# Key and value loads in fifteen pieces, and the second pair's input strips between the first steps

## The diff under test

The keys and values of an image are loaded in fifteen DMAs in place of five: each of the five is cut along the regions into strips 0 to 2, 3 and 4, 5 and 6. In the loop they are issued over 26 steps (offsets `KV_AT`: 0, 1, 3, 5, 7, 8, 10, ..., 25) in place of one in every second step of ten; those of image 0 start at step 68 in place of 70, those of image 1 at step 2 of the next pair in place of 6, and may go on past step 18 of it. The routing loads come at steps 68 and 4. For pair 0 the first image's pieces are issued ahead of the first step, cut by cut, as soon as the strips of a cut are in DRAM. The seven input strips of pair 1 are no longer loaded and quantized ahead of the first step, but at steps 1, 5, 9, ... of pair 0.

```diff
 X_AT, X_EVERY = 62, 5
+XF_AT, XF_EVERY = 1, 4
 ROUTE_AT = 62
-A_LOAD, B_LOAD = 70, 6
+ROUTE_A, ROUTE_B = 68, 4
+A_LOAD, B_LOAD = 68, 2
 QK_DMAS, V_DMAS = 3, 4
-KV_DMAS = 5
+KV_CUTS = ((0, 3), (3, 5), (5, 7))
+KV_PARTS = [(n, cut) for cut in KV_CUTS for n in range(5)]
+KV_DMAS = len(KV_PARTS)
+KV_AT = [25 * i // (KV_DMAS - 1) for i in range(KV_DMAS)]
...
-def x_item(h):
+def x_item(p, h, pairs):
 
-    return [(k, h - X_AT - X_EVERY * k) for k in range(NW) if 0 <= h - X_AT - X_EVERY * k <= 3]
+    ahead = [(p + 2, k, h - X_AT - X_EVERY * k) for k in range(NW) if p + 2 < pairs]
+    first = [(1, k, h - XF_AT - XF_EVERY * k) for k in range(NW) if p == 0]
+    return [(q, k, off) for q, k, off in ahead + first if 0 <= off <= 3]
...
-        def keys_values(eng, q, i, n):
+        def keys_values(eng, q, i, part):
 
+            n, (s0, s1) = part
             if n < 3:
-                src = qk_d[bass.ds(q, 1), i, C:2 * C, n // 2, :].rearrange("o (g c) n -> (o c) g n", g=NG)
-                dst = ks[i][n:NP3:3].rearrange("p g r t -> p g (r t)").bitcast(F32)
+                src = qk_d[bass.ds(q, 1), i, C:2 * C, n // 2, ST * s0:ST * s1].rearrange("o (g c) n -> (o c) g n", g=NG)
+                dst = ks[i][n:NP3:3, :, NW * s0:NW * s1].rearrange("p g r t -> p g (r t)").bitcast(F32)
             else:
-                src = v_d[bass.ds(q, 1), i].rearrange("o t r n -> (o t) (r n)")
-                dst = vs[i][64 * (n - 3):64 * (n - 3) + 64].rearrange("p r n -> p (r n)")
+                src = v_d[bass.ds(q, 1), i, :, NW * s0:NW * s1].rearrange("o t r n -> (o t) (r n)")
+                dst = vs[i][64 * (n - 3):64 * (n - 3) + 64, NW * s0:NW * s1].rearrange("p r n -> p (r n)")
             eng.dma_start(dst, src).then_inc(kv_loaded[i], 16)
...
-                if 0 <= h - A_LOAD < 2 * KV_DMAS and (h - A_LOAD) % 2 == 0:
-                    keys_values(eng, p + 1, 0, (h - A_LOAD) // 2)
+                if h - A_LOAD in KV_AT:
+                    keys_values(eng, p + 1, 0, KV_PARTS[KV_AT.index(h - A_LOAD)])
             local = h if kind == "lead" else h - STEPS
+            if local == B_LOAD and kind == "loop":
+                gathered(eng, p, STEPS)
             if local >= 0 and kind != "last":
-                if local == B_LOAD and kind != "lead":
-                    gathered(eng, p, STEPS)
-                if 0 <= local - B_LOAD < 2 * KV_DMAS and (local - B_LOAD) % 2 == 0:
-                    keys_values(eng, p if kind == "lead" else p + 1, 1, (local - B_LOAD) // 2)
-
-        def first_loads(eng):
-
-            staged_all(eng, 0)
-            queries(eng, 0, 0, [(g, h) for g in range(NG) for h in range(HG)])
-            for n in range(KV_DMAS):
-                keys_values(eng, 0, 0, n)
+                if local - B_LOAD in KV_AT:
+                    keys_values(eng, p if kind == "lead" else p + 1, 1, KV_PARTS[KV_AT.index(local - B_LOAD)])
+            elif h < R and h - B_LOAD in KV_AT:
+                keys_values(eng, p, 1, KV_PARTS[KV_AT.index(h - B_LOAD)])
+
+        def first_loads(eng, h):
+
+            for cut in KV_CUTS:
+                if h == min(P_AT + P_EVERY * cut[1] + 4, A_LOAD - 1):
+                    staged(eng, 0, cut[1])
+                    if cut[0] == 0:
+                        queries(eng, 0, 0, [(g, h) for g in range(NG) for h in range(HG)])
+                    for n in range(5):
+                        keys_values(eng, 0, 0, (n, cut))
...
             def before():                                   # SyncE
                 for k in range(NW):
                     load_x(0, k)
                 for h in range(P_AT, A_LOAD):
                     stage(0, h)
-                for k in range(NW):
-                    load_x(1, k)
                 route(0, 0)
...
             def before():                                   # GpSimd
-                for q in range(2):
-                    for k in range(NW):
-                        for off in (2, 3):
-                            quantize(q * NW + k, NW if q and k == 0 else None, None, k, off)
-                pool.wait_ge(S["xq_done"], 1 + 2 * NW)
+                for k in range(NW):
+                    for off in (2, 3):
+                        quantize(k, None, None, k, off)
+                pool.wait_ge(S["xq_done"], 1 + NW)
...
             def before():                                   # ScalarE
                 for h in range(P_AT, A_LOAD):
                     strip_ahead(0, h)
-                for k in range(NW):
-                    magnitude(NW + k)
-                first_loads(act)
+                    first_loads(act, h)
```

More of the change, by code:

```diff
@@ L259, in loads, with staged @@
                 if h == A_LOAD:
-                    staged_all(eng, p + 1)
+                    staged(eng, p + 1, NW)
                     gathered(eng, p, R)
-                if 0 <= h - A_LOAD < 2 * KV_DMAS and (h - A_LOAD) % 2 == 0:
-                    keys_values(eng, p + 1, 0, (h - A_LOAD) // 2)
+                if h - A_LOAD in KV_AT:
+                    keys_values(eng, p + 1, 0, KV_PARTS[KV_AT.index(h - A_LOAD)])
             local = h if kind == "lead" else h - STEPS
+            if local == B_LOAD and kind == "loop":
+                gathered(eng, p, STEPS)
             if local >= 0 and kind != "last":
-                if local == B_LOAD and kind != "lead":
-                    gathered(eng, p, STEPS)
-                if 0 <= local - B_LOAD < 2 * KV_DMAS and (local - B_LOAD) % 2 == 0:
-                    keys_values(eng, p if kind == "lead" else p + 1, 1, (local - B_LOAD) // 2)
-        def first_loads(eng):
-            staged_all(eng, 0)
-            queries(eng, 0, 0, [(g, h) for g in range(NG) for h in range(HG)])
-            for n in range(KV_DMAS):
-                keys_values(eng, 0, 0, n)
-        def staged_all(eng, q):
-            eng.wait_ge(S["qk_staged"], (q + 1) * (16 * QK_DMAS * NW))
+                if local - B_LOAD in KV_AT:
[10 more added lines that the diff above has]
+                        keys_values(eng, 0, 0, (n, cut))
+        def staged(eng, q, strips):
+            eng.wait_ge(S["qk_staged"], (q * NW + strips) * (16 * QK_DMAS))
             settled(eng)
-            eng.wait_ge(S["v_staged"], (q + 1) * (16 * V_DMAS * NW))
+            eng.wait_ge(S["v_staged"], (q * NW + strips) * (16 * V_DMAS))
             settled(eng)
@@ L372, in step @@
                     stage(p + 1, h)
-                    if h == A_LOAD - 2:
+                    if h == ROUTE_A:
                         gathered(sp, p, R)
                         route(p + 1, 0)
-                    for k, off in x_item(h):
-                        if off == 0:
-                            next_x(p, k)
+                for q, k, off in x_item(p, h, PAIRS):
+                    if off == 0:
+                        load_x(q, k)
                 local = h if kind == "lead" else h - STEPS
@@ L381, in step @@
                     q = p if kind == "lead" else p + 1
-                    if local == B_LOAD - 2:
+                    if local == ROUTE_B:
                         if kind != "lead":
@@ L396, in step @@
                             sp.dma_start(out[bass.ds(p, 1), :, s:s + 1].rearrange("o p s n -> (o p) (s n)"), ot[:, s % 2]).then_inc(out_stored[s % 2], 16)
[L398 to L402, removed]
             def before():
@@ L531, in step @@
             def step(p, h, kind):
[L533 to L540, removed]
+                for q, k, off in x_item(p, h - 1, PAIRS):
+                    if off == 2:
+                        pool.wait_ge(S["xq_ready"], q * NW + k + 1)
+                        settled(pool)
+                    if off == 3:
+                        pool.wait_ge(S["xq_done"], 1 + q * NW + k + 1)
+                        settled(pool)
                 if live(h + AHEAD, kind):
@@ L546, in step @@
                     fetch(p, h + AHEAD + 1)
-                if kind == "loop":
-                    for k, off in x_item(h):
-                        quantize((p + 2) * NW + k, (p + 2) * NW if k == 0 else None, p * STEPS + h + 1, k, off)
+                for q, k, off in x_item(p, h, PAIRS):
+                    quantize(q * NW + k, q * NW if k == 0 else None, p * STEPS + h + 1, k, off)
             def before():
@@ L820, in step @@
                     strip_ahead(p + 1, h)
-                    for k, off in x_item(h):
-                        if off == 2:
-                            magnitude((p + 2) * NW + k)
+                for q, k, off in x_item(p, h, PAIRS):
+                    if off == 2:
+                        magnitude(q * NW + k)
                 if kind != "lead":
```

## The program it belongs to

```python
def reference(x, ...):
    x = conv3x3(round(min(1, abs(x)) * 7) / 7, sign(W) * mean(abs(W))) + b
    x = x + bilevel_routing_attn(layernorm(x, ln1_g, ln1_b), wqkv, bqkv, wo, bo)
    return x + mlp(layernorm(x, ln2_g, ln2_b), w1, bm1, w2, bm2)

def bilevel_routing_attn(x, wqkv, bqkv, wo, bo):
    q, k, v = split(x @ wqkv + bqkv)
    qr, kr, vr = to_regions(q), to_regions(k), to_regions(v)      # B, 49, 64, 64
    _, idx = top_k(einsum('brc,bsc->brs', qr.mean(2), kr.mean(2)), 4)
    kg, vg = kr[idx], vr[idx]                                     # B, 49, 4 * 64, 64
    attn = softmax(einsum('brqhd,brkhd->brhqk', qh, kh) * scale)  # 8 heads of 8
    return einsum('brhqk,brkhd->brqhd', attn, vh) @ wo + bo
```

## Where the time went without the edit

| | before |
|---|---|
| median of 3 runs | 5325.53 us |
| the profiled execution, its own time | 5347.15 us |
| its span in the trace | 5345.3 us |
| TensorE matmul busy | 4539.0 us, 85% |
| VectorE busy | 3450.0 us, 65% |
| ScalarE busy | 3255.1 us, 61% |
| GpSimd busy | 2752.0 us, 51% |
| mean granted TensorE clock | 0.939 of full |
| chain that ended last | TensorE 51%, DMA 16%, ScalarE 9%, VectorE 7% |
| of that, DMA `max_d<-tr` | 11% |

### Its profile

How to read it: one execution, slowest core, us unless ns; L and a number is a source line. 1 busy time by engine, 2 the same in 40 slices (tenths; PEclk the granted TensorE clock), 3 DMA queues, 4 the chain that set the end, 5 groups by cost and what they waited for, 6 DMA issues and landing times.

```text
span 5345.3 us, 207378 instructions
## 1 busy us (share of the span) xinstructions
PE 4539.0 (85%) x68754; PEld 3141.5 (59%) x68754; DVE 3450.0 (65%) x7969; ACT 3255.1 (61%) x6282; POOL 2752.0 (51%) x9656
## 2 busy tenths in 40 slices
PE   2388888988889898888988889898888988889888
PEld 1165565655656565665656656565665656666564
DVE  2266666766667666666766767566666766667675
ACT  1156656666665766656665665656666575666656
POOL 1245555554555645555564555545555464555563
PEclk9589999999999999999999999999999999999999
DMA  1334343333423343343333433343343333334311
GB/s 55 97 96 107 78 109 83 101 88 93 110 72 107 83 106 98 87 113 75 98 86 95 113 79 104 78 105 95 85 120 73 107 80 102 102 78 112 85 36 33
DMA packets 626836, 484.61 MB, mean 91 GB/s; under 512 B 483792, under 2 KB 613968, under 8 KB 615536
## 3 DMA queue, kind: packets, MB, share of 16 engines
q10 hardware_dynamic: 335360, 205.62, 17.3%
q1 hardware_dynamic: 290416, 265.73, 16.9%
HBM read 262.38 MB, written 208.73 MB: 88 GB/s over the span
## 4 chain that ended last, share of the span: by engine, by line
PE 51%; DMA 16%; ACT 9%; DVE 7%; issue 6%; DVEq 4%; ACTq 3%; SPq 2%; POOL 2%; POOLq 0%
PE ps L988 11%; DMA max_d<-tr 11%; PE ps L1002 8%; PE ps L1019 8%; PE ps L881 4%; PE ps L938 4%; DMA xin<-in_x 4%; DVEq L223 3%; ACTq L237 3%; DVE mx L724 3%; ACT hid L813 3%; PE ps L901 2%; ACT pt L832 2%; ACT L199 2%; PE ps L974 2%
## 5 line engine op out<-in xcount | busy, mean ns | idle before, releaser
L724 DVE TENSOR_REDUCE mx<-ps 128x4 f32<-128x1024 f32 x1568 | 1921.1, 1225 | 1482.2 <-PE ps L988 1134.3
L832 ACT ACTIVATE pt<-ps 128x512 f32<-128x512 f32 x3136 | 1692.4, 592 | 758.7 <-PE ps L1002 722.9
L506 POOL COPY vg<-vs 64x64 f32 x6272 | 1528.6, 244 | 786.2 <-POOL kg L490 585.8
L490 POOL CAST kg<-ks 96x128 fp32r x3136 | 855.4, 297 | 1309.7 <-PE ps L1002 986.8
L988 PE MATMUL ps<-kg,qm 96*128 96x256 f32 x6272 | 1312.6, 333 | 243.9 <-DVE mx L724 132.6
L988 PEld LDWEIGHTS ps<-kg,qm 96*128 96x128 f32 x6272 | 924.0, 197 | 881.0 <-issue 756.0
L1002 PE MATMUL ps<-qm,kg 97*128 97x256 f32 x6272 | 1096.7, 297 | 198.0 <-ACT pt L832 141.7
L1002 PEld LDWEIGHTS ps<-qm,kg 97*128 97x128 f32 x6272 | 909.9, 199 | 264.0 <-issue 152.9
L1019 PE MATMUL ps<-pt,vg 128*32 128x64 f32 x50176 | 1064.5, 227 | 0.0
L1019 PEld LDWEIGHTS ps<-pt,vg 128*32 128x32 f32 x50176 | 804.9, 113 | 220.1 <-issue 23.7
L643 DVE CAST kg<-ks 96x128 fp32r x3136 | 637.0, 246 | 97.1 <-issue 93.7
(11 more groups left out here) (109 smaller groups left out, 3864.5 us busy)
## 6 DMA issues: line engine op xcount, KB each, us to landing
qk_d<-stg SPq DMA_DIRECT2D x224, 448.0 KB
qm<-qk_d ACTq DMA_DIRECT2D x1792, 42.0 KB
ks<-qk_d ACTq DMA_DIRECT2D x96, 784.0 KB, 6.3
vs<-v_d ACTq DMA_DIRECT2D x64, 784.0 KB, 7.3
xin<-in_x SPq DMA_DIRECT2D x119, 224.0 KB, 2.9
xi_d<-xi SPq DMA_DIRECT2D x112, 224.0 KB
qk_d<-stg SPq DMA_DIRECT2D x112, 224.0 KB
max_d<-tr SPq DMA_DIRECT2D x1568, 2.0 KB
```

The costliest lines, as they stand in the source:

```text
L490: j = pool.tensor_copy(kg[slot][0:NP3, :, 2 + k, :], ks[place(m)[0]][0:NP3, :, bass.ds(region, 1), :].rearrange("p g o t -> p g (o t)"))
L506: j = pool.tensor_copy(dst.rearrange("p j (e x) -> p j e x", e=2)[:, :, :, 0:HD], vs[place(m)[0]][rows, bass.ds(region, 1), :].rearrange(" ...
L724: v.tensor_reduce(mx[h % 2][:].rearrange("p (g j e) -> p g j e", g=2, j=2)[:, :, :, 0], ps[:, 0:2, :].rearrange("p g (j k) -> p g j k", j= ...
L832: act.activation(pt[m % 2][:, c], ps[:, 2 + c, :], ACT.Exp, scale=float(HD) ** -0.5).then_inc(S["pt_ready"], 1)
```

## On the chip

New time over old: 0.9734, so faster.

The kernel with the change takes 5186.89 us, the median of 4 runs (5179.03 to 5195.27 us); the kernel before took 5326.55 us in the same comparison (4 runs, 5316.54 to 5348.36 us). The ratio is 0.9734, with a 95% interval of 0.9712 to 0.9755: 140 us faster. The profiled execution took 5179.03 us with a span of 5177.2 us, against 5345.3 us of before. Both profiled executions lie at or near an end of their ranges, so the 168 us between the spans are more than the 140 us between the medians.

What follows compares the result with a forecast made beforehand. The prediction took a lead-in, then 1568 steps with TensorE busy nine tenths of the time. 5325.5 - 39 (lead-in) - 130 (hop wait) + 40 (issues) gave about 5196 us, between 5090 and 5285; faster by over 1% had 0.84.

Steps and rivals of the forecast that it cites:

- 55 us from the start of the first step: Lead-in: pair 1's strips and the load of all keys and values leave the path; first step near 190 us, 55 us earlier.
- 39 us in sum: Lead-in: the 55 us earlier start, less about 6 us and about 10 us of costs, leaves 39 us gained.
- The last landing: Lead-in: after the last cut's five issues (3 us), its landing was estimated at 9 us before the first step.
- the 6 us for issues in ScalarE's strip chain: Lead-in cost: the earlier cuts put issues and a wait into ScalarE's strip chain, about 6 us.
- The 10 us for the strips of pair 1 among the first steps: Cost in pair 0: seven strips share the first steps with the gathers on GpSimd, about 10 us.
- 90 us forecast: Loop in sum: 130 us gained from the wait for the maxima, less 40 us for ScalarE's added issues.
- 130 us off the time: Loop: of VectorE's 347.3 us wait for the 2 KB hop, 130 us were counted as gained.
- TensorE is the next limit: Loop: TensorE limits next and its strip work keeps some idle time, so only 130 of 347.3 us count.
- Pieces of a third let hops through sooner: Loop: hops of 2 KB, waiting behind 784 KB loads, pass sooner with pieces of a third; basis of the 130 us.
- its strongest opposite case: Loop: hops wait nearly as long behind a third, in three times as many places; loop loses 100 us, 5390 us; slower 0.04.
- The clock: Loop: TensorE's clock is 0.89 and 0.94 where loads run, full between them; no us were assigned to it.
- 40 us of 186 counted: Loop cost: 310 added issues at 0.60 us are 186 us of ScalarE's time, of which 40 us reach the path.

## Looking back

### Why the time came out near the forecast, and which step of it failed

**The main cause.** The kernel became 2.66% faster (140 us), a good quarter of it in the lead-in and the rest in the loop, where the key and value loads hold up the 2 KB transfer of the maxima less than before. What frees it is the direction of the cut, by which the contiguous runs become short. With fifteen pieces at the steps of the change, but cut by partitions so that the runs keep 12.5 KB, the kernel took 5360 us, 1.0025 of before; cut along the regions, with runs of 5.4 and 3.6 KB, 0.9734. VectorE's wait for the maxima was 311.4 us in the one and 105.4 us in the other. With ten pieces the two cuts gave 0.9957 and 0.9818. Neither small issues (the fifteen pieces by partitions) nor spreading (five whole loads over 26 steps, 1.0082) brings it. The same short runs issued three at a time at the old steps cut the wait as well, from 330 to 123 us, though the bytes that stand in the queue are those of a whole load; but of the loop's 2.0% they brought only 0.7%. The time needed both, short runs and pieces that lie apart.

**How a hop is held.** A hop is the transfer of one step's maxima. The loads are issued by ScalarE and the maxima by SyncE, on two queues (q10 and q1 of the profile). From a hop's issue to its last packet the median was 1.26 us without a load beside it, 4.31 us beside a load in the kernel before, 2.25 us with fifteen pieces by partitions and 1.75 us with the change. Before, 60 of a load's 64 runs started in the median while a hop waited. The Trainium skill ("DMA: Bandwidth & Descriptors", "Queues, rings and completion order") says that each DMA engine takes turns between the queues that have work for it, and leaves one only at the end of a packet, typically of 9 to 17 descriptors. The trace agrees as far as a hop did not get in behind one run of 12.5 KB (0.86 us), but waited 3 us longer than without a load; no record here names the engine of a packet, so no run shows the turns themselves.

**The lead-in: right in sum.** The forecast took 55 us from the start of the first step and gave back 16, 39 us in sum. The first scores began at 195.8 in place of 246.7 us, 51 us earlier, and with the new lead-in alone, the loop's loads left as before, the kernel was 0.70% faster, 37 us (27 to 48). Its terms were of another size, and in part offset each other. The last landing was put at 9 us and took 4.95 us, against 17.91 us before. Of the costs, the 6 us for issues in ScalarE's strip chain showed as expected: its last strip ended its projections 7 us later (177.9 against 170.8 us). The 10 us for the strips of pair 1 among the first steps were 3.9 us with the new lead-in alone (pair 0 took 313.9 us, against 310.0 us before) and 3.0 us with the whole change, in which steps 14 to 42 took 93.9 in place of 84.5 us and the earlier ones less. So most of the 14 us between the 51 us at the first step and the 37 us at the end was not traced; the interval, which goes up to 48 us, leaves it open.

**The loop: right in sum, 90 us forecast and some 104 measured (about 90 to 120 by the intervals), but by terms of another size.** The forecast counted 130 us off the time for the 347.3 us that VectorE waited for the maxima. The wait fell by 242 us, and 135 us came back as a wait of the same instruction for TensorE's scores (1134.3 to 1268.9 us). That TensorE is the next limit was said in advance; the return is 56% of what was freed. It shows by stretches too: in steps 0 to 14 the wait fell by 8.4 us and the time by 6.2, in steps 14 to 28 the wait fell by 3.3 and the time rose by 0.6.

**The step that failed: "Pieces of a third let hops through sooner", taken as enough for the gain.** Size of the issue was given as the cause. Thirds by partitions did let the single hop through sooner: VectorE's longest wait for one fell from 5.9 to 3.7 us, and the median from a hop's issue to its last packet, beside a load, from 4.31 to 2.25 us. But the wait was spread over more places (213 in place of 170) with 311.4 us in sum, and the whole gain of the loop was lost. This is the outcome that the forecast held up as its strongest opposite case, a wait in three times as many places, though not by its mechanism, a hop held nearly as long; it happens, but with long runs only. That the forecast came out is luck in this step: a cut along the regions also shortens the run, which it did not name.

**The clock: a term that the sum left out.** The forecast named the lower clock where the loads run (0.89 and 0.94, and full clock between them) and gave it no term. TensorE's 68754 matmuls took 4539.0 us at a mean granted clock of 0.939 before, 4474.3 us at 0.957 with the change, and 4584.6 us at 0.935 with fifteen pieces by partitions. So part of the difference between these kernels lies in the time of TensorE's own work. In the six windows of 30 us, three before and three after, the clock is 1.00 in the two where TensorE is busiest (28.26 and 27.15 us) and 0.89 to 0.94 in the others (22.83 to 26.98 us). That fewer waits raised the clock fits this and is not shown, nor how much of the loop's gain is the clock's.

**ScalarE's added issues: 40 us of 186 counted, not measured alone.** The 186 us took all 310 at 0.60 us; a value load's issue took 0.49 us, so they are 173 us by the trace. The issue of a key load takes 0.6 us whether it moves 784 or 224 KB. That issues can cost is seen in the chain: with three back to back it went through 1.9 us of issues ahead of the gelu, and the kernel was at 0.9859 in place of 0.9734. But that difference is one of spacing, with the same number of issues. With ten issues in place of fifteen the kernel was slower, its runs being longer and its pieces larger, so the price of the number alone stays open.

**What else stays open.** The start of the loads moved from steps 70 and 6 to 68 and 2 together with the spreading; it was not tried alone. With long runs spreading made the loop 1.5% longer, with short ones 1.3% shorter. For long runs the trace shows a single hop of 5.64 us at one load and stores of strips that meet the last one; how much of the difference each makes was not measured. Nor do the runs tell the length of a run from every property that goes with it; they rule out the bytes of an issue, the bytes queued, the number of issues and the number of partitions (whole loads have as many as the region cuts) each as the sole cause. Why a run of 12.5 KB takes more time for its bytes than a short one (0.86 us against 0.23 us for 5.4 KB) stays open too.

### What to carry to other kernels

When a small transfer on the critical path shares the DMA engines with bulk loads, cut the loads so that each contiguous run becomes short, and compare hop waits and packet sizes before and after; fifteen pieces by partitions were as many issues here, left the long packets and gained nothing. Then spread the pieces: the issuing engine pays 0.5 to 0.6 us for each, and three back to back delay what stands behind them. Against the same kernel with whole loads at the old steps, short runs alone gave 0.7%, and spreading alone, with its start two and four steps earlier, lost 1.5%; together they gave 2.0%. And expect only part of a freed wait in the time: here 242 us of waiting were 107 us once the wait for the next engine was counted.

### What the runs showed of the hardware

- The issue of a key load on ScalarE took 602 ns in the median for 784 KB and 607 ns for 224 and 336 KB, so three pieces cost it three times one load. That of a value load took 486 and 488 ns.
- A key load of 784 KB landed in 6.3 us, a piece of 224 KB in 3.1 us and one of 336 KB in 3.8 us: two sevenths of the bytes took half of the time, in the medians of the profile. Spread over 26 steps the whole load still took 6.2 us.
- The record of a packet of 12.5 KB was 0.86 us long in the median, of one of 5.4 KB 0.23 us and of one of 3.6 KB 0.14 us.
- The chain follows a 2 KB transfer for 5.64 us at a load of 784 KB in runs of 12.5 KB. A piece with half of the bytes and the same runs can hold one as long, though the median is shorter (2.25 us to the last packet in place of 4.31); in the chain of the kernel with fifteen pieces by partitions, at its first piece of image 0 (start us, us, what):

```profile
1693.16 5.90 DMA max_d<-tr
```

- Five loads two steps apart cost less than the same five each in its own six or seven steps: 317.5 against 324.8 us for a pair, and 0.9930 against 1.0082 of before. The latter also begin two and four steps earlier.
